# Four transformer blocks on one core: the last half chunk of the MLP placed side by side in the array, with a new order of work

## The diff under test

- The half chunk of fc1 (64 rows) is now computed for the two batches of a pair in two column tiles of the array (`tile_position=(0, 64 * u)`), 128 columns each, with 64 weight columns in place of 128; the result stands with batch 0 on partitions 0 to 63 and batch 1 on 64 to 127. Its gelu takes 128 partitions x 128 in place of 64 x 256.
- fc2's last product takes 64 rows of the array for each batch (`fc2_last`), its weights are stored twice, and the two batches go to two banks. The bias of fc2, formerly a row of ones in the half chunk, is a bf16 matmul of its own; `gate2` is two instructions.
- In the stack of bf16 parts ScalarE's second copy writes both of its places (`second_part`), in place of a second copy by VectorE. The inverse root of queries and keys takes a Newton step and one third-order step in place of three Newton steps. The copy of kT for even batches of blocks 1 and 3 goes from ScalarE to VectorE (`KT_DVE`).
- In set-up the conditioning loads of blocks 2 and 3 come ahead of the other weights, the last three loads of x go from ScalarE's to SyncE's queue, ScalarE stores the modulation of block 0 and reads back its first half, the other reads follow inside the pipeline, and the statistics of batches 4 to 15 move from set-up into steps 0 to 2. The last conditioning rows are stored as 32 rather than 17.
- All engines have a new order of their pieces in a step, and the banks a new table with new waits.

```diff
-HT_BANK = 3, 5
+HT_BANK = 4, 3
...
-T2_BANK, W_BANK = 6, 2
-F_BANK = 4, 6, 7
-KT_DVE = ()
+W_FIRST = 0
+T2_BANK = 4
+W_BANK = (2, 5)
+F_BANK = 5, 2, 5
+KT_DVE = (0,)
...
             load_ws(sp, 0)
-            load_w(sp, 0)
             load_ada(sp, 2)
             load_ada(sp, 3)
+            load_w(sp, 0)
+            for q in range(1, 4):
+                load_x(sp, q)
...
+            gates(0)
+            act.wait_ge(ada_gate, 1)
+            act.wait_ge(ada_mod, 2)
+            keep_mod(act, 0)
+            act.wait_ge(mod_out[0], 32)
+            for j in range(PAIRS // 2):
+                load_mod(act, 0, 0, j)
+            gates(1)
...
             conditioning(1)
-            for q in range(1, 4):
-                first_statistics(q)
...
-                dst = bank[F_BANK[c // 2]][:, (c % 2) * 2 * T:(c % 2 + 1) * 2 * T]
                 cols = slice(FC1 + c * P, FC1 + (c + 1) * P)
-                pe.matmul(dst, wa[:, w, cols], h2A[:, par, :], start=True, stop=False)
-                pe.matmul(dst, ws[:, w, cols], h2B[:, par, :], start=False, stop=True).then_inc(fc1_pe[c], 1)
+                if c < FC - 1:
...
+                cols = slice(FC1 + c * P, FC1 + FF)
+                for weights, of, first in ((wa, h2A, True), (ws, h2B, False)):
+                    for u in range(2):
+                        mm = pe.matmul(bank[F_BANK[2]][FL * u:FL * (u + 1), 0:T], weights[:, w, cols],
+                                       of[:, par, u * T:(u + 1) * T], start=first, stop=not first,
+                                       tile_position=(0, FL * u))
+                mm.then_inc(fc1_pe[c], 1)
 
             def fc2(p, u, chunks):
...
+                dst = bank[W_BANK[u]][:, 0:C]
+                if 0 in chunks:
+                    (w_after if u == W_FIRST else wB_after)(p)
+                    pe.matmul(dst, busy[0:KS, 0:P], ws[:, w, B2:B2 + C], start=True, stop=False)
+                pe.wait_ge(gelu_rdy[chunks[0] // 2], p + 1)
                 for c in chunks:
...
-                    k = P if c < FC - 1 else FL + 1
-                    mm = pe.matmul(bank[W_BANK][:, u * C:(u + 1) * C], gT[0:k, par, c, u * T:(u + 1) * T],
-                                   w2[0:k, w, c, :], start=(c == 0), stop=(c == FC - 1))
...
+                    pe.matmul(dst, gT[:, par, c, u * T:(u + 1) * T], w2[:, w, c, :], start=False, stop=False)
+
+            def fc2_last(p):
...
+                for u in range(2):
+                    r = slice(FL * u, FL * (u + 1))
+                    mm = pe.matmul(bank[W_BANK[u]][:, 0:C], gT[r, par, FC - 1, 0:T], w2[r, w, FC - 1, :],
+                                   start=False, stop=True)
+                mm.then_inc(fc2_pe, 1)
...
                 fc1(t - 5, 3)
+                query_scores(2 * t - 3, 1)
                 fc1(t - 5, 4)
                 query_scores(2 * t - 3, 0)
+                fc2(t - 5, 0, (0, 1))
+                key_scores(2 * t - 4, 1)
+                fc2(t - 5, 0, (2, 3))
+                key_scores(2 * t - 4, 0)
+                fc2(t - 5, 1, (0, 1))
+                hT(2 * t)
+                fc2(t - 5, 1, (2, 3))
+                values(2 * t - 4, 0)
+                fc2_last(t - 5)
...
-                    act.copy(stack[:, b % 2, :, 3 * SW:3 * SW + D], heads(rem[:, b % 2, :])).then_inc(x2_rdy, 1)
+                    at = b % 2 * 2 * H * HW + 3 * SW
+                    dst = bass.AP(stack, at, [[4 * H * HW, P], [H * HW - SW, 2], [HW, H], [SW, 2], [1, D]])
+                    src = bass.AP(rem, b % 2 * 2 * C, [[4 * C, P], [C, 2], [D, H], [0, 2], [1, D]])
+                    act.copy(dst, src).then_inc(x2_rdy, 1)
...
-            def second_slots(b):
-                if is_batch(b):
-                    dve.wait_ge(x2_rdy, b + 1)
-                    copy_slots(b, 3, 2, 1, 1, slots2)
```

More of the change, by code:

```diff
@@ L29 @@
 KB = CR + 1
+KA = 2 * CR
 KS = 6 * CR + 3
@@ L37 @@
 QKV, FC1, PROJ, ADA = 0, 3 * C, 3 * C + FF, 4 * C + FF
-SCOLS = FC1 + FC * P
+B2 = FC1 + FF
+SCOLS = B2 + C
 WCOLS = ADA
@@ L54 @@
 NORMED = (False, True, False, True)
-Q_STEPS = 12
-FIRST_FILL, ADA_FILL = 12, 2
+Q_STEPS = 10
+CUBE = (3 / 8) ** 0.5
+FIRST_FILL, ADA_FILL = 12, 10
 QT_BUFS, V_BUFS = 4, 4
@@ L59 @@
 WA_AT = 23
-HT_BANK = 3, 5
+HT_BANK = 4, 3
 QKV_BANK = 1, 0
 TQ_BANK = 4, 7
[L63 to L70, removed]
-T2_BANK, W_BANK = 6, 2
-F_BANK = 4, 6, 7
-KT_DVE = ()
+TK_BANK = 6, 2
+MT_BANK = 6, 7
+AV_BANK = 1, 3
+OB_BANK = 2, 3
+OT_BANK = 6, 5
+PJ_BANK = 2, 0
+S_BANK = (5, 4, 4, 6), (6, 3, 7, 4)
+K_BANK = (3, 6, 5, 7), (5, 3, 2, 7)
+W_FIRST = 0
[3 more added lines that the diff above has]
+KT_DVE = (0,)
 def build(nc, x_in, cT, wcat, wlast, masks, wproj, w2cat, aff, qkaff, ident, out):
@@ L159, in build @@
         s_a = sb("s_a", [P, 2 * B])
[L160 removed]
+        s_b = sb("s_b", [KA, 2 * B])
         sc1 = sb("sc1", [P, C])
@@ L271, in load_ada, with load_x, keep_mod @@
             eng.dma_start(ada_a[:, l, :], wcat[l, 0:P, ADA:]).then_inc(ld_ada[l // 2], 16)
-            eng.dma_start(ada_b[:, l, :], wcat[l, P:P + KB, ADA:]).then_inc(ld_ada[l // 2], 16)
+            eng.dma_start(ada_b[:, l, :], wcat[l, P:P + KA, ADA:]).then_inc(ld_ada[l // 2], 16)
+        def load_x(eng, q):
+            eng.dma_start(x[:, 4 * q:4 * q + 4, :], x_in[4 * q:4 * q + 4].rearrange("b t c -> t b c")
+                          ).then_inc(ld_x[q], 16)
+        def keep_mod(eng, l):
+            for half in range(2):
+                row = 2 * B * (2 * (l % 2) + half)
+                eng.dma_start(scratch[:, l, half * 3 * C:(half + 1) * 3 * C], m_sb[row:row + B, l // 2, :]
+                              ).then_inc(mod_out[l > 0], 16)
         def load_ws(eng, l):
@@ L295, in next_ws, with first_loads @@
                 load_ws(sp, l)
[L297 to L315, removed]
-            sp.wait_ge(ada_mm, 2)
[L317 to L322, removed]
+            sp.wait_ge(ada_mod, 2)
+            sp.wait_ge(ada_gate, 2)
+            keep_mod(sp, 1)
+            sp.wait_ge(ada_mod, 4)
+            sp.wait_ge(ada_gate, 4)
+            for l in range(2, L):
+                keep_mod(sp, l)
+            sp.wait_ge(ada_mm, 2)
+            sp.wait_ge(mod_out[0], 32)
+            def first_loads(t):
+                if t < PAIRS // 2:
+                    load_mod(sp, 0, 0, PAIRS // 2 + t)
+                if t < PAIRS:
+                    load_mod(sp, 0, 1, t)
+                if t == 0:
+                    next_ws(1)
+                elif t == 1:
+                    sp.dma_start(qk_g[:], qkaff[:, 0, :].partition_broadcast(P)).then_inc(ld_qk, 16)
+                    sp.dma_start(qk_b[:], qkaff[1, 1, :].partition_broadcast(P)).then_inc(ld_qk, 16)
+                elif t == 2:
+                    load_w(sp, 1)
+                elif t == 3:
+                    sp.wait_ge(mod_out[1], 32 * (L - 1))
             def maxima_rows(b):
@@ L515, in s01_after @@
+                    after((s2_read, b), (tq_read, b), (hT_read, b + 2), (s3_read, b - 1), (T2_read, b // 2 - 4),
                           (s1_read, b - 2))
                 else:
[L517 to L520, removed]
+                    after((mT_read, b - 1), (oT_read, b - 3), (s3_read, b - 1), (tk_read, b - 1),
+                          (k1_read, b - 3), (s0_read, b - 2))
@@ L522, in s23_after @@
+                    after((ob_read, b - 2), (av_read, b - 2), (k1_read, b - 2), (hT_read, b + 2),
+                          (k0_read, b - 3), (s1_read, b - 2))
             def s23_after(b):
                 if b % 2 == 0:
[L524 to L527, removed]
-                else:
[L529 to L532, removed]
+                    after((tq_read, b), (hT_read, b + 2), (s3_read, b - 1), (T2_read, b // 2 - 4),
+                          (s1_read, b - 2), (s2_read, b - 2))
@@ L534, in mT_after @@
+                    after((tk_read, b), (k1_read, b - 2), (s0_read, b - 1), (mT_read, b - 2), (oT_read, b - 4),
+                          (s3_read, b - 2))
+                else:
+                    after((tq_read, b), (k3_read, b - 2), (mT_read, b - 2), (k3_read, b - 3), (s2_read, b - 2))
+                    after((T2_read, b // 2 - 3), (s1_read, b - 1), (s2_read, b - 1), (tq_read, b - 1),
+                          (hT_read, b + 1), (s3_read, b - 2))
             def mT_after(b):
                 if b % 2 == 0:
-                    after((tq_read, b + 1), (k3_read, b - 1), (k2_read, b - 2), (k0_read, b - 2),
-                          (f2_read, b // 2 - 4), (mT_read, b - 2))
+                    after((oT_read, b - 2), (s3_read, b), (tk_read, b), (k1_read, b - 2), (s0_read, b - 1),
+                          (mT_read, b - 2))
@@ L551, in k01_after @@
+                    after((s0_read, b + 1), (mT_read, b), (oT_read, b - 2), (s3_read, b), (tk_read, b),
+                          (k1_read, b - 2))
+                else:
+                    after((oT_read, b - 2), (wB_read, b // 2 - 3), (k2_read, b - 1), (f2_read, b // 2 - 3),
```

(176 more changed lines are left out.)

254 lines of the change are left out of this document (106 added, 148 removed).

## What the kernel has to compute

```python
mod = jax.nn.silu(c) @ w_ada + b_ada
sh_msa, sc_msa, g_msa, sh_mlp, sc_mlp, g_mlp = jnp.split(mod, 6, axis=1)
xn = _ln(x, 1e-06) * (1 + sc_msa[:, None, :]) + sh_msa[:, None, :]
q, k, v = split_heads(xn @ w_qkv + b_qkv)              # 16 heads of 9
q, k = _ln(q, 1e-05, qn_g, qn_b), _ln(k, 1e-05, kn_g, kn_b)
attn = jax.nn.softmax(jnp.einsum('bqhd,bkhd->bhqk', q, k) * scale, axis=-1)
o = jnp.einsum('bhqk,bkhd->bqhd', attn, v).reshape(B, N, C) @ w_proj + b_proj
x = x + g_msa[:, None, :] * o
xn2 = _ln(x, 1e-06) * (1 + sc_mlp[:, None, :]) + sh_mlp[:, None, :]
m = jax.nn.gelu(xn2 @ w1 + b1, approximate=False) @ w2 + b2
x = x + g_mlp[:, None, :] * m
```

## The kernel as it stood

| | before |
|---|---|
| median of 3 runs | 684.94 us (684.89 to 686.67) |
| profiled execution, its own time | 685.45 us |
| its span in the profile | 683.7 us |
| mean granted TensorE clock | 0.955 |
| busy in the span: PE / DVE / ACT / POOL | 602.2 / 545.8 / 483.1 / 392.9 us |
| instructions | 22141 |

### Its profile

One profiled execution on the slowest core, in us unless ns is written; L12 is line 12 of the kernel. 1 busy time (PEld: TensorE's weight loads), 2 busy tenths in 40 slices (PEclk: granted clock), 3 DMA queues, 4 the chain that ended last, 5 costly groups with the idle time before them and its releaser, 6 DMA issues.

```text
span 683.7 us, 22141 instructions
## 1 busy us (share of the span) xinstructions
PE 602.2 (88%) x7312; PEld 428.9 (63%) x7312; DVE 545.8 (80%) x1639; ACT 483.1 (71%) x1159; POOL 392.9 (57%) x1100
## 2 busy tenths in 40 slices
PE   4357779999999989989999999999999999999976
PEld 1034557676666667766777666676666666776655
DVE  1566787787989899999888888787999999999622
ACT  0024556777788888888876776767788889888744
POOL 3043344445666666666666544445777888885522
PEclk7567999999999999999999999999999999999989
DMA  9391000111111111221112112201111101000000
GB/s 272 119 391 54 2 30 20 37 55 56 55 56 55 56 56 35 84 80 55 56 56 55 55 55 79 76 23 52 57 56 54 57 29 29 4 12 3 12 28 27
DMA packets 29325, 41.75 MB, mean 61 GB/s; under 512 B 5454, under 2 KB 27086, under 8 KB 29214
## 3 DMA queue, kind: packets, MB, share of 16 engines
q1 hardware_dynamic: 26958, 39.09, 18.0%
q10 hardware_dynamic: 2256, 1.25, 0.7%
HBM read 38.14 MB, written 1.40 MB: 58 GB/s over the span
## 4 chain that ended last, share of the span: by engine, by line
PE 64%; DVE 15%; issue 8%; DMA 4%; ACT 4%; POOL 3%; SPq 2%; DVEq 0%; ACTq 0%; POOLq 0%
PE bank L809 11%; PE bank L726 9%; PE bank L795 8%; PE bank L643 5%; PE bank L656 4%; PE bank L709 4%; PE bank L686 4%; DMA mod<-in_wcat 2%; PE bank L670 2%; PE bank L762 2%; DVE mx L1303 2%; PE bank L796 2%; PE bank L763 2%; DMA qkT<-mT 2%; ACT e L946 2%
## 5 line engine op out<-in xcount | busy, mean ns | idle before, releaser
L1303 DVE TENSOR_REDUCE mx<-bank 128x4 f32<-128x512 f32 x256 | 166.3, 680 | 21.9 <-PE bank L686 21.4
L946 ACT ACTIVATE e<-bank 128x512 f32<-128x512 f32 x256 | 138.6, 601 | 31.6 <-PE bank L709 30.1
L809 PE MATMUL bank<-w,gT 128*128 128x144 f32 (+1 forms) x640 | 106.1, 298 | 0.0
L726 PE MATMUL bank<-e,v 128*32 128x128 f32 x2048 | 84.7, 285 | 14.7 <-ACT e L946 14.7
L795 PE MATMUL bank<-h2A,wa 128*128 128x256 f32 x320 | 93.1, 387 | 1.6 <-ACT h2A L972 1.6
L809 PEld LDWEIGHTS bank<-w,gT 128*128 128x128 f32 (+1 forms) x640 | 85.4, 190 | 6.3
L1567 POOL TENSOR_TENSOR stack<-rem,stack 128x144 bf16<-128x144 f32 x128 | 57.9, 473 | 52.2 <-ACT stack L925 52.0
L643 PE MATMUL bank<-wa,hA 128*128 128x432 f32 x128 | 62.1, 568 | 11.6 <-DVE o L1324 10.9
L726 PEld LDWEIGHTS bank<-e,v 128*32 128x32 f32 x2048 | 50.1, 111 | 32.4 <-issue 21.6
L1582 POOL TENSOR_TENSOR m<-mx,zeros 128x16 bf16<-128x16 f32 x64 | 17.1, 267 | 89.7 <-DVE mx L1303 89.7
L998 ACT ACTIVATE gT<-bank 128x512 f32<-128x512 f32 (+1 forms) x96 | 48.6, 523 | 18.1 <-PE bank L796 16.9
(11 more groups left out here) (146 smaller groups left out, 1481.2 us busy)
## 6 DMA issues: line engine op xcount, KB each, us to landing
mod<-mod_scratch SPq DMA_DIRECT2D x64, 432.0 KB, 4.6
wa<-in_wcat SPq DMA_DIRECT2D x4, 576.0 KB, 7.1
qkT<-mT SPq DMA_DIRECT2D x128, 6.0 KB
mod<-in_wcat SPq DMA_DIRECT2D x4, 432.0 KB
ws_raw<-in_wlast SPq DMA_DIRECT2D x4, 414.6 KB
w<-in_w2cat SPq DMA_DIRECT2D x4, 360.0 KB, 9.3
x<-in_x ACTq DMA_DIRECT2D x4, 288.0 KB, 12.6
out_x<-x SPq DMA_DIRECT2D x8, 144.0 KB, 1.9
```

What stands on the lines that cost most here:

```text
L726: mm = pe.matmul(bank[AV_BANK[par]][VW * a:VW * (a + 1), h * T:(h + 1) * T], v_flat[:, at_head:at_head + VW], e[:, par, g * GRP + a, :], s ...
L809: mm = pe.matmul(bank[W_BANK][:, u * C:(u + 1) * C], gT[0:k, par, c, u * T:(u + 1) * T], w2[0:k, w, c, :], start=(c == 0), stop=(c == FC - 1))
L946: act.activation(e[:, par, g * GRP:(g + 1) * GRP, :], bank[K_BANK[par][g]][:], ACT.Exp, scale=float(D) ** -0.5).then_inc(e_rdy[g], 1)
L1303: dve.tensor_reduce(mx[:, par, g * GRP:(g + 1) * GRP], bank[S_BANK[par][g]][:].rearrange("p (h k) -> p h k", k=T), AX_X, ALU.max).then_inc ...
```

## A guess before measuring

The prediction took TensorE's work to bound the kernel between pipeline fill and drain. From 685 us it took 13 for the half chunk, 6 for the start and 2 for waits: 664 us, between 650 and 678.

## On the chip

New time over old: 0.9546, so faster.

| | before | after |
|---|---|---|
| median of 4 runs | 685.71 us (684.89 to 686.67) | 654.63 us (653.36 to 655.86) |
| ratio to before | | 0.9546, 95% interval 0.9518 to 0.9574 |
| span of the profiled execution | 683.7 us | 654.1 us |
| mean granted TensorE clock | 0.955 | 0.961 |

What follows compares the result with a forecast made beforehand.

Steps and rivals of the forecast that it cites:

- TensorE's work bounds the pair, so less work is a shorter pair: Between pipeline fill and drain: TensorE busy 92 and 94 of 100 us, so cutting its work shortens each of 32 pairs.
- The half chunk saves 0.42 us per pair, 13 us in all: In the MLP: fc1's half chunk 0.27 us instead of 0.54, fc2 0.15 less; 0.42 x 32 pairs = 13 us.
- The two last products sit in different rows of the array and overlap: In fc2: ten matmuls of 0.275 us become nine such times plus two bias products of about 0.06; gain 0.15 per pair.
- The start gives 6 us, by the order of the loads and by the statistics that leave the path: In set-up: the late second conditioning load and some 4 us of VectorE statistics leave the path; 6 us.
- The new order gives 2 us of the waits: In the pipeline: the new order of the engines' pieces takes 2 us more off the waits.
- The strongest way to slower, 1 us more of waits per pair on the wider copies or a bank: In 32 pairs: TensorE waits 1 us more on ScalarE's wider copies or a bank, ending near 696 us; slower 0.07.

## Afterwards

### Why the prediction was right, and with which wrong steps

The main cause of the gain is the new form of the MLP in the new order of the work: those two together are worth 19.7 of the 31 us. With both put back, and the new set-up and VectorE's relief (a copy per batch and two steps of the root fewer) kept, the kernel took 0.9833 of the time before; with both in, 0.9546. The traces agree. From the first batch to the last the kernel before took 574.0 us; with set-up and VectorE's relief alone it was 573.4, with the new order as well 566.3, with the new form too 555.0. The new order took 14.4 us off TensorE's waits and put 7.3 us onto its work; the new form then took 13.3 us off its work and put 2.0 onto its waits. The form does not pay everywhere: with the order of before, and fc2's two last products apart, each at the end of its own batch, it made the kernel 20.6 us slower (1.0134). That order with the two products side by side was not run. The other 11 us came from the start: the first batch begins 12.7 us earlier, and 2.1 were lost in the drain.

- **TensorE's work bounds the pair, so less work is a shorter pair.** Right in part. TensorE is busy for 524.2 of the 555.0 us between the first and the last batch. But of the 19.0 us that fell there only 8.4 are less work, where the forecast had 13, and 10.6 are fewer waits, where it had 2.
- **The half chunk saves 0.42 us per pair, 13 us in all.** The size came out by luck: with the old form put back in the new order the kernel took 12.4 us more by the times, 8.9 by the spans and 11.3 between the first and the last batch. It was not made up as forecast. The forecast set 0.27 us for fc1's half chunk, as if two tiles in different columns cost one of half the length, and one product's 0.275 for the last two of fc2. The chain of waits shows 0.43 and 0.45, and 0.17 for each bias product where 0.06 was set. Against the 0.54 us of fc1's whole chunk and 2.93 of fc2 in the kernel before, that is no gain at all: 0.43 + 3.11 = 3.54 against 3.47. The gain arises because the new order cuts the MLP into shorter pieces among bf16 scores, where the old form costs 0.74 + 3.38 = 4.12 us. There a whole fp32 chunk behind bf16 scores took 0.63 us in place of 0.43. The bias product stands between the scores and an fp32 product and costs next to nothing: 0.17 + 0.54 us together, where the old form had 0.69 and 0.76. Whether the price behind scores comes of bf16 or of their 60 or 63 rows was not tried apart, but the rows are likelier: in the kernel before, two products of fc2 took 0.69 us behind scores of 63 rows and 0.55 behind a transpose of 128 rows, both bf16.
- **The two last products sit in different rows of the array and overlap.** Half wrong: both took 0.45 us, where two whole ones take 0.54 or more, and one was set at 0.275. In the changed kernel they stand side by side, once per pair. Each at the end of its own batch's fc2, in the order of before, they lengthened their pair of products by 0.19 us and the transpose behind by 0.15, twice per pair. The Trainium skill, TensorEngine Tiling (Array Packing), section Tiling Modes, says that a change of tiling mode drains the engine; these 0.15 to 0.19 us fit that, but no run shows a drain apart from them.
- **The start gives 6 us, by the order of the loads and by the statistics that leave the path.** The term was too small, because its largest cause was left out. The first batch starts 12.7 us earlier. With the set-up of before put back alone, 32 rows kept and the filling matmuls behind each conditioning product two again in place of ten, it started 4.9 us later, near the 6 of the forecast, but the last batch only 1.3: the statistics left the path to the first batch and stand on the chain behind it, at 35.5 and 54.1 us. In time that set-up cost 5.1 us, with the spans 1.1 apart. What the forecast did not price was the height of four small loads. With 17 rows in place of 32, of which 15 are zeros, the first conditioning product began at 15.0 in place of 10.5 us, the first batch 5.9 us later and the last 5.8, and the kernel took 7.4 us more. The Trainium skill, DMA: Bandwidth & Descriptors, section Why a DMA increments its semaphore by 16 and not by 1, says that a copy runs on the largest number of engines up to 16 that divides the slowest dimension of its source and of its target; by that rule it is 1 engine for 17 rows and 16 for 32. The times agree; no run here shows on how many engines a load ran.
- **The new order gives 2 us of the waits.** Too small: 12.4 us of TensorE's waits went between 100 and 600 us, the 12.7 for the exponentials above all. It is not all gain: with the MLP of before, the new order was worth 7.3 us, 14.4 fewer waits less 7.3 more work by the traces.
- **The strongest way to slower, 1 us more of waits per pair on the wider copies or a bank.** It did not come: no wait of TensorE on the wider copy is among the long ones, and the longest on a bank is 7.4 us in 500, where it was 9.7. The reverse was seen in the new order. With VectorE's second copy, third Newton step and ScalarE's copies of kT put back, the kernel took 705.41 us, with TensorE waiting 18.5 us in 500 on VectorE's copies. With the order of before, VectorE's lighter load left the wait for exponentials at 12.7 us and the batches at 573.4 us. So the relief saves nothing by itself, but at the places tried the new order needs it. How much each of its three parts gives was not tried.

The forecast of 664 us lay 9 us above the result, since the start and the waits were set too low by more than TensorE's work was set too high.

### What to carry to other kernels

Price an instruction from the rows at the place where it will stand, with what runs ahead of it and behind it, and not from a row at its old place: here nearly the same change of form cost 21 us in one order and saved 12 in another. Products that use part of the array's rows did well together, once per pair, and badly at the end of each group; that was not tried apart from the order. Look at the number of rows of every small load on the path that starts the kernel: padding 17 rows to 32 was worth 6 to 7 us.

### What the runs showed of the hardware

- One fp32 product of 128 weight columns and 256 columns of data took 0.43 us behind its like and 0.63 behind bf16 scores of 60 rows, in the same kernel. Two fp32 products of fc2 took 0.55 us behind a bf16 transpose of 128 rows and 0.69 behind bf16 scores of 63 rows.
- Two fp32 products of 64 rows each, into two banks, took 0.45 us together, in place of 0.55 to 0.69 for two whole ones. One of them ending a group of whole ones lengthened it by 0.19 us and the next transpose by 0.15.
- A load of 108 KB in 32 rows was done sooner than one of 57 KB in 17 rows: the product that waits for two of them began 4.5 us earlier.
